# Winograd convolution on TensorE: rows stored without gaps, and one matmul for the 128 wide rows of two images

## The diff under test

The rows of the transformed tiles had a pitch of 58 elements (a zero on either side of 56 pixels), tile by tile; now the pitch is 57, so that one zero serves as the end of a row and the start of the next, and all rows of one Winograd point lie in one piece. A matmul reads that piece as one run, of 227 elements for four rows and 170 for three, and leaves one sum between rows that nothing uses; before it read 4 or 3 runs of 56. For the 128 wide outputs one matmul now reads two such runs, of image A and image B, into one PSUM bank: 454 or 340 columns. R keeps its two matmuls on the column halves, each of one run. A bank now belongs to a point rather than to a tile, so ScalarE's copies are of both images at one point. TensorE needs A and B together at the start of a step (apart from the very first). VectorE does `halve`, `rows` and `add_x` once for A and B together and once for R, and their place in its order moves: `halve` of A and B, and `rows` of R, come later. The differences are stored by row instead of by tile.

```diff
-WP = W + 2
+WP = W + 1
+
+CELLS = -(-(MAXT * POINTS * WP + 1) // 16) * 16
...
-        prod = sb("prod", [P, 3, STAGES, CHAINS, MAXT * W])
-        rest = sb("rest", [P, 3, CHAINS, MAXT * W])
-        part = sb("part", [P, 2, MAXT, OUT, W])
+        v = sb("v", [P, POINTS * MAXT * W])
+
+        va = sb("va", [P, 2, 2, 2, CELLS], F16)
+        vr = sb("vr", [P, 2, CELLS], F16)
+        st = sb("st", [P, 2, 2, 2, CELLS], F16)
+
+        prod = sb("prod", [P, STAGES, CHAINS, 2 * MAXT * W])
+        prod_r = sb("prod_r", [P, STAGES, CHAINS, MAXT * W])
+        rest = sb("rest", [P, CHAINS, 2 * MAXT * W])
+        rest_r = sb("rest_r", [P, CHAINS, MAXT * W])
+        part = sb("part", [P, 2 * MAXT, OUT, W])
...
+        def planes_of(cells, n):
+
+            return cells[:, 0:POINTS * n * WP].rearrange("p (r c) -> p r c", c=WP)[:, :, 1:WP]
...
-            def stage_of_products(stage, t, j):
+            def terms(stage, chain, parts, stacks):
+
+                s = CHAINS * stage + chain
+                for kx in range(KX):
+                    yield ua[:, 0, s, kx], parts(s, 0, kx)
+                    yield ua[:, 1, s, kx], parts(s, 0, kx)
+                    yield ua[:, 0, s, kx], parts(s, 1, kx)
+                for kx in range(KX):
+                    yield ur[:, s, kx], stacks(s, 0, kx)
+                yield ul[:, s], stacks(s, 0, KX - 1)
+                yield us[:, s], stacks(s, 1, 0)
+
+            def paired(stage, chain, j, images, start):
 
                 n, kp = TILES[j], j % 2
-                images = (t,) if t != R else (0, 1)
-                couts = slice(0, P) if t != R else slice(P, CH)
+                to = ps[:, chain, 0:2 * n * WP].rearrange("p (i c) -> p i c", i=2)[:, images, 0:n * WP - 1]
+                for i, (lhs, rows_) in enumerate(terms(
+                        stage, chain,
+                        lambda s, part, kx: va[:, kp, images, part, s * n * WP + kx:(s + 1) * n * WP + kx - 1],
+                        lambda s, which, kx: st[:, kp, images, which, s * n * WP + kx:(s + 1) * n * WP + kx - 1])):
+                    mm = nc.tensor.matmul(to, lhs[:, 0:P], rows_, start=(start and i == 0), stop=(i == TERMS - 1),
+                                          skip_group_check=not (start and stage == 0 and images.start == 0))
+                return mm
+
+            def single(stage, j):
+
+                n, kp = TILES[j], j % 2
                 for chain in range(CHAINS):
...
+                    sides = [terms(stage, chain,
+                                   lambda s, part, kx, i=i: va[:, kp, i, part,
+                                                               s * n * WP + kx:(s + 1) * n * WP + kx - 1],
+                                   lambda s, which, kx, i=i: st[:, kp, i, which,
+                                                                s * n * WP + kx:(s + 1) * n * WP + kx - 1])
+                             for i in (0, 1)]
+                    for i_term, both in enumerate(zip(*sides)):
+                        for i, (lhs, rows_) in enumerate(both):
+                            mm = nc.tensor.matmul(ps[i * REST:(i + 1) * REST, R_BANK + chain, 0:n * WP - 1],
+                                                  lhs[:, P:CH], rows_,
+                                                  start=(stage == 0 and i_term == 0), stop=(i_term == TERMS - 1),
+                                                  skip_group_check=stage > 0)
+                return mm
 
...
+                        if stage == 0:
+                            pe.wait_ge(low_ready[A], k + 1)
+                            pe.wait_ge(stacked[j % 2][0], STACK_INC * (2 * n + j // 2 + 1))
+                            if k:
+                                pe.wait_ge(low_ready[B], k + 1)
+                                pe.wait_ge(stacked[j % 2][1], STACK_INC * (2 * n + j // 2 + 1))
+                        if k == 0:
+                            pe.wait_ge(weights_ready, stage + 1)
+                        if (j, stage) == (2, 2) and not last:
+                            average(n + 1, 1)
+                        pe.wait_ge(copied[AB_X], STAGES * k + stage + 1)
+                        if k == 0 and stage == 0:
+                            paired(stage, AB_X, j, slice(0, 1), True)
+                            pe.wait_ge(low_ready[B], k + 1)
+                            pe.wait_ge(stacked[j % 2][1], STACK_INC)
+                            paired(stage, AB_X, j, slice(1, 2), False).then_inc(products, 1)
+                        else:
+                            paired(stage, AB_X, j, slice(0, 2), stage == 0).then_inc(products, 1)
+                        if (j, stage) == (2, 0) and not last:
+                            average(n + 1, 0)
+                        pe.wait_ge(copied[AB_Y], STAGES * k + stage + 1)
+                        paired(stage, AB_Y, j, slice(0, 2), stage == 0).then_inc(products, 1)
+                        pe.wait_ge(copied[R], STAGES * k + stage + 1)
+                        single(stage, j).then_inc(products, 1)
...
-            def copy_stage(stage, k, t, j):
-
-                n, c = TILES[j] * W, t // 2
-                act.wait_ge(products, STEP_PRODUCTS * k + 3 * stage + t + 1)
+                to = va[:, j % 2, t, 0] if t != R else vr[:, 0]
+                nc.scalar.mul(planes_of(to, n), v[:, 0:POINTS * n * W].rearrange("p (r c) -> p r c", c=W),
+                              rstd[:, par, t:t + 1]).then_inc(high_ready, 1)
+
+            def copy_stage(stage, k, slot, j):
+
+                n = TILES[j]
+                act.wait_ge(products, STEP_PRODUCTS * k + 3 * stage + slot + 1)
                 if stage == 0:
-                    act.wait_ge(halved, 3 * k + t + 1)
+                    act.wait_ge(halved, 2 * k + slot // 2 + 1)
                 else:
-                    act.wait_ge(rowed[t], k + 1)
-                nc.scalar.mul(prod[:, t, stage, :, 0:n], ps[:, CHAINS * t:CHAINS * (t + 1), 0:n], unscale[:, c:c + 1])\
-                  .then_inc(copied[t], 1)
+                    act.wait_ge(rowed[slot // 2], k + 1)
+                if slot != R:
+                    nc.scalar.mul(prod[:, stage, slot, 0:2 * n * W].rearrange("p (t c) -> p t c", c=W),
+                                  ps[:, slot, 0:2 * n * WP].rearrange("p (t c) -> p t c", c=WP)[:, :, 0:W],
+                                  unscale[:, 0:1]).then_inc(copied[slot], 1)
+                else:
+                    sums = ps[:, R_BANK:R_BANK + CHAINS, 0:n * WP].rearrange("p b (t c) -> p b t c", c=WP)
+                    nc.scalar.mul(prod_r[:, stage, :, 0:n * W].rearrange("p b (t c) -> p b t c", c=W),
+                                  sums[:, :, :, 0:W], unscale[:, 1:2]).then_inc(copied[R], 1)
...
+                by_row = lambda first: g[:, first:first + OUT * n].rearrange("p (t i) c -> p i t c", i=OUT)
+                nc.vector.tensor_tensor(diff[:, 0:OUT * n * W].rearrange("p (i t c) -> p i t c", i=OUT, c=W),
+                                        by_row(2), by_row(0), ALU.subtract).then_inc(diffed, 1)
...
+                nc.vector.scalar_tensor_tensor(planes_of(src[:, 1], n),
+                                               v[:, 0:POINTS * n * W].rearrange("p (r c) -> p r c", c=W),
+                                               rstd[:, par, t:t + 1], planes_of(src[:, 0], n),
+                                               ALU.mult, ALU.subtract).then_inc(low_ready[t], 1)
+
+            def finals(unit, j):
+
+                return (prod, rest, 2 * TILES[j]) if unit == PAIRED else (prod_r, rest_r, TILES[j])
+
+            def halve(k, unit, j):
+
+                held, half, tiles = finals(unit, j)
+                dve.wait_ge(copied[(AB_Y, R)[unit]], STAGES * k + 3)
+                nc.vector.scalar_tensor_tensor(half[:, :, 0:tiles * W], held[:, 0, :, 0:tiles * W], 2.0,
+                                               held[:, 1, :, 0:tiles * W], ALU.mult, ALU.subtract).then_inc(halved, 1)
+
+            def rows(k, unit, j):
+
+                held, half, tiles = finals(unit, j)
+                dve.wait_ge(copied[(AB_Y, R)[unit]], STAGES * k + 4)
+                dve.wait_ge(halved, 2 * k + unit + 3)
+                if unit == SINGLE:
+                    dve.wait_ge(finished[PAIRED], k + 1)
+                at = lambda src: src[:, 0:tiles * W].rearrange("p (t c) -> p t c", c=W)
+                plus1, minus2 = (at(held[:, 1, c]) for c in (0, 1))
+                plus0, minus5 = (at(held[:, 2, c]) for c in (0, 1))
+                minus1, plus2 = (at(half[:, c]) for c in (0, 1))
+                to = part[:, 0:tiles]
                 nc.vector.scalar_tensor_tensor(to[:, :, 0], plus2, 0.5, plus0, ALU.mult, ALU.add)
                 nc.vector.tensor_tensor(to[:, :, 1], minus2, minus1, ALU.add)
                 nc.vector.scalar_tensor_tensor(to[:, :, 2], plus2, 2.0, plus1, ALU.mult, ALU.add)
                 nc.vector.scalar_tensor_tensor(to[:, :, 3], minus5, 4.0, minus1, ALU.mult, ALU.add)\
...
```

(107 more changed lines are left out.)

31 lines of the change are left out of this document (9 added, 22 removed).

## The computation

```python
def _gn(v, G=32, eps=1e-5):
    B_, C_, H_, W_ = v.shape
    g = v.reshape(B_, G, C_ // G, H_, W_)
    m = jnp.mean(g, axis=(2, 3, 4), keepdims=True)
    s = jnp.var(g, axis=(2, 3, 4), keepdims=True)
    return ((g - m) / jnp.sqrt(s + eps)).reshape(v.shape)

# conv: 3 x 3, padding 1, stride 1, as patches times weights
out = jnp.einsum('bkl,ok->bol', cols, weight) + bias[None, :, None]

x = x + conv(_gn(x), L0_conv_weight, L0_conv_bias)
```

## Where the time went without the edit

| | |
|---|---|
| median of 3 runs | 1513.2 us (1512.68 to 1513.95) |
| profiled execution | 1511.88 us, span 1510.1 us |
| TensorE matmul busy | 1448.2 us (96%) |
| VectorE busy | 1373.5 us (91%) |
| ScalarE busy | 915.5 us (61%) |
| TensorE clock granted | 0.998 of full speed |
| chain that ended last | TensorE 83%, VectorE 9%, ScalarE 3% |

### Its profile

One profiled execution on the slowest core, in us unless ns is written; L12 is line 12 of the kernel. 1 busy time (PEld: TensorE's weight loads), 2 busy tenths in 40 slices (PEclk: granted clock), 3 DMA queues, 4 the chain that ended last, 5 costly groups with the idle time before them and its releaser, 6 DMA issues.

```text
span 1510.1 us, 50141 instructions
## 1 busy us (share of the span) xinstructions
PE 1448.2 (96%) x21648; PEld 1369.0 (91%) x21648; DVE 1373.5 (91%) x2804; ACT 915.5 (61%) x1538; POOL 91.2 (6%) x133
## 2 busy tenths in 40 slices
PE   1499999999999999999999999999999999999998
PEld 0399999999999999999999999999999999999997
DVE  7988989989898998989999898998989899898994
ACT  6275573846648475673947658485674947558332
POOL 1010010101001010010101001010000101001000
PEclk9999999999999999999999999999999999999999
DMA  6454738557385654738556374754728456474542
GB/s 183 125 146 120 224 106 231 133 160 204 78 239 132 187 153 129 228 89 239 144 162 183 93 229 127 206 147 133 229 71 259 132 163 173 116 217 117 132 111 87
DMA packets 85086, 239.31 MB, mean 158 GB/s; under 512 B 14720, under 2 KB 14848, under 8 KB 78720
## 3 DMA queue, kind: packets, MB, share of 16 engines
q1 hardware_dynamic: 84864, 236.10, 56.3%
HBM read 79.17 MB, written 77.07 MB: 103 GB/s over the span
## 4 chain that ended last, share of the span: by engine, by line
PE 83%; DVE 9%; ACT 3%; DMA 2%; issue 1%; SPq 1%; POOL 0%; ACTq 0%; DVEq 0%; POOLq 0%
PE ps L361 83%; DMA out<-xt 1%; DVE va L664 1%; DVE diff L625 1%; DVE xt L698 1%; ACT unread L426 1%; DVE v L651 1%; DVE vr L664 1%; DMA xt<-w_cols 1%; ACT va L479 0%; DVE v L654 0%; DVE rest L672 0%; DMA xt<-x 0%; DVE v L648 0%; ACT unread L410 0%
## 5 line engine op out<-in xcount | busy, mean ns | idle before, releaser
L361 PE MATMUL ps<-va,ua 128*128 128x224 f16 (+3 forms) x13824 | 1093.9, 249 | 19.9 <-DVE va L664 15.7
L361 PEld LDWEIGHTS ps<-va,ua 128*128 128x128 f16 (+1 forms) x13824 | 881.1, 102 | 89.3 <-issue 36.4
L491 ACT ACTIVATE prod<-ps,unscale 128x448 f32<-128x448 f32 (+1 forms) x576 | 325.5, 581 | 369.1 <-PE ps L361 365.2
L361 PE MATMUL ps<-st,ur 128*128 128x224 f16 (+3 forms) x4608 | 487.6, 248 | 0.0
L361 PEld LDWEIGHTS ps<-st,ur 128*128 128x128 f16 (+1 forms) x4608 | 312.8, 102 | 2.8
L361 PE MATMUL ps<-st,us 128*128 128x224 f16 (+3 forms) x1536 | 286.3, 247 | 0.0
L361 PE MATMUL ps<-st,ul 128*128 128x224 f16 (+3 forms) x1536 | 285.8, 247 | 0.0
L664 DVE SCALAR_TENSOR_TENSOR va<-v,rstd,va 128x1008 f16<-128x1008 f32 (+1 forms) x128 | 184.8, 1444 | 95.4 <-ACT va L479 95.2
L479 ACT ACTIVATE va<-v,rstd 128x1008 f16<-128x1008 f32 (+1 forms) x128 | 163.0, 1274 | 112.7 <-DVE v L656 112.6
L698 DVE SCALAR_TENSOR_TENSOR xt<-part,biases,xt 128x896 f32<-128x896 f32 (+1 forms) x192 | 197.4, 1028 | 0.1
L625 DVE TENSOR_TENSOR diff<-xt 128x896 f32<-128x896 f32 (+1 forms) x192 | 185.7, 967 | 0.2
(11 more groups left out here) (74 smaller groups left out, 638.1 us busy)
## 6 DMA issues: line engine op xcount, KB each, us to landing
xt<-x SPq DMA_DIRECT2D x32, 1232.0 KB, 8.9
st<-vr SPq DMA_DIRECT2D x192, 174.0 KB, 3.3
out<-xt SPq DMA_DIRECT2D x64, 448.0 KB, 4.9
st<-vr SPq DMA_DIRECT2D x192, 130.5 KB, 3.5
out<-xt SPq DMA_DIRECT2D x64, 336.0 KB, 4.3
xt<-x SPq DMA_DIRECT2D x32, 616.0 KB, 12.5
out<-xt SPq DMA_DIRECT2D x64, 224.0 KB, 3.0
st<-vr SPq DMA_DIRECT2D x64, 173.9 KB, 3.9
```

The costliest lines, as they stand in the source:

```text
L361: mm = nc.tensor.matmul(ps[at, CHAINS * t + chain, 0:n * W], lhs, tile_of(i, which, kx), start=(stage == 0 and i_term == 0), stop=(i_term ...
L491: nc.scalar.mul(prod[:, t, stage, :, 0:n], ps[:, CHAINS * t:CHAINS * (t + 1), 0:n], unscale[:, c:c + 1])\
```

## Forecast, written ahead of the run

TensorE was taken to bound the steady part; shorter matmuls would take 32 us off it, a few us would come back as its waits, leaving about 28 us: 1485 us, range 1466 to 1512.

## Measured

Run time went up by 1.5%.

The changed kernel takes 1535.54 us (median of four, 1534.14 to 1537.26) against 1513.24 us (1512.68 to 1513.95) in the same runs. The ratio is 1.015, 95% interval [1.0134, 1.0166].

The account below looks back on a forecast made before the run.

Parts of the forecast that it names:

- TensorE bounds the steady part.: Steady part: TensorE sets the time, busy in 399.6 of 400 us at full clock, VectorE in 371.6.
- The matmuls would save 32 us.: TensorE's matmuls: (4.7 + 3.6 + 2.0 + 1.5) ns x 2,688 takes 32 us off TensorE.
- the term for R: R's matmul pairs on TensorE: gain of some 2 ns with four rows and 1.5 ns with three.
- The share that was given to jumps between runs of 56: TensorE's matmuls: about 1.0 ns for each jump between runs, three or two of them, over the column time.
- VectorE's merged operations save some 0.3 us a step: VectorE: merged operations save some 0.3 us a step, but its order gets tighter.
- B's earlier deadline uses up the slack and costs a few us.: Step start: B is needed there, no longer 2.8 us in; a few us of gain return as TensorE's waits.
- The step that failed: VectorE's order: it gets tighter, with `halve` of both images ahead of the heavy stretch, part of a few us lost.
- The strongest way to the other side: TensorE's matmuls: excess is proportional to columns, so added columns cost 1.3% more of about 1,430 us: 1531 us; slower 0.13.

## Afterwards

### Why the prediction was wrong

The prediction was 1485 us, 28 us faster; the kernel became 22 us slower. **The main cause is the new place of two operations in VectorE's order.** With both put back and nothing else touched, the changed kernel took 1501.45 us for 1535.54: the order costs 34 us, and all the rest of the change gives 11. The same two moves alone in the kernel before made it 1532.86 us for 1512.42, so 20 of the 34 us come from the order by itself. The other 14 need the rest of the change beside it, most likely the earlier deadline of B (see below); no run takes them apart. The second reason for the miss is smaller: with the order put back the gain was still 11 us and not 28, as the matmuls saved less than forecast.

- **"TensorE bounds the steady part."** Right for the kernel before, where TensorE was busy in 399.6 of 400 us; but there was hardly anything to spare behind it. The engines wait for one another in a circle (VectorE makes B's rows, ScalarE their high part, VectorE the low part, and in the third step of an image pair the path goes on through the statistics, GpSimd and TensorE), and this circle was just a little shorter than TensorE's work, which a busy share of VectorE of 93% and of ScalarE of 64% does not show.
- **The matmuls would save 32 us.** The direction was right, the size was not. The prediction put 1.0 ns on each jump between runs and 2.3 ns on each matmul; with these two figures the term for R comes to 1.7 and 1.2 ns, not the 2 and 1.5 that it used, and the sum to 30 us. A paired matmul takes 194 and 146 ns where 192.5 and 145.0 were forecast; the matmuls of R, forecast at 2 and 1.5 ns less, gained about 1 ns (1.40 and 1.07 us for a chain before, 1.39 and 1.05 after). TensorE's stages save 18 us. The share that was given to jumps between runs of 56 was wrong: a single matmul of one run of 227 columns took 98.1 to 98.6 ns, where the two figures give 96.9, and four runs of 56 took 98.6. Removing the jumps pays the added columns and little more. With the order put back and each paired matmul issued as two, the kernel took 1508.46 us for 1501.45: 7 of the 11 us gained come from having half as many matmuls for A and B.
- **VectorE's merged operations save some 0.3 us a step.** Right: 25.6 us less busy in all, 0.4 us a step. With the late order it brought no gain that showed: the kernel before took 1532.86 us with it, the changed kernel 1535.54.
- **B's earlier deadline uses up the slack and costs a few us.** Right as a step, but it does not explain the loss by itself. TensorE did wait at the start of steps of four tiles, 15.2 us by the trace. With each step's first chain of matmuls made for image A alone and then for B alone, which puts the deadline 1.4 us later, the time fell by only 4.7 us, to 1530.87, and TensorE's waits at the statistics rose from 45.9 to 50.4 us. A lower clock and added matmuls hid a part of that gain; image pairs at full clock were 0.8 us shorter, an estimated 13 us in all. With the deadline kept and the order undone the waits at the starts shrank to 3.8 us, and the kernel was faster than before. The deadline costs much only where the late order makes B late.
- **The step that failed** is the one on VectorE's order. The prediction named `halve` of both images ahead of the heavy stretch and took it for part of a few us; it was worth 17.5 us. It did not see that `rows` of R moved as well, worth 16.5 us. That operation frees the buffer into which ScalarE copies R's stage 1 sums, and that copy stands in ScalarE's queue ahead of the high part of B. Moving `rows` behind the transform of B made ScalarE wait 107.4 us in 31 waits for it, where it had never waited, and `low` of B started 3.18 us behind the transform instead of 1.48.
- **The strongest way to the other side**, 1531 us, came near the measured time by luck, by a mechanism that did not happen: it had TensorE's work 1.3% longer by the added columns, but its stages became 1.3% shorter.

A part of what `rows` of R cost may have gone through GpSimd; what it is worth was not tried by itself. The statistics' spread was split in 1.3 us before (754.17 to 755.48) and in 1.7 us after (767.21 to 768.95), where the second of four small operations fell together with VectorE's `add_x` of R. That second operation took 874 ns in the mean of the changed kernel, and 232 ns both before the change and with `rows` of R put back alone. GpSimd's timeline, then VectorE's, of the changed kernel:

```profile
767.21 0.24 POOL L614 CAST pieces<-split_spread 128x4 bf16<-128x4 f32 x1 [19.30 <-ACT split_spread L499]
767.54 0.88 POOL L616 TENSOR_TENSOR remain<-split_spread,pieces 128x4 f32<-128x4 f32 x1
```

```profile
767.45 0.92 DVE L743 SCALAR_TENSOR_TENSOR xt<-part,biases,xt 128x672 f32<-128x672 f32 x1
```

The operation on four elements ends at 768.42, as VectorE's ends at 768.37; the same operation took 0.20 us before the change (at 754.44). The Trainium skill, in "SBUF — State Buffer", section "Who interferes with whom", states that a VectorE instruction with two inputs in SBUF contends with a GpSimd instruction that reads SBUF, as the second input comes through a shared read interface. This trace agrees: `add_x` reads two tiles in SBUF, and 0.88 us stand for 0.20.

The Trainium skill, in "TensorE: Matmul & The Clock Gate", section "Back-to-back issue gap", gives N / 2.4 + 2.5 ns for an isolated matmul. Here, with a weight load between any two, the traces have 5.1 ns over the columns at 454 (194.3 less 189.2), 4.7 at 340 and 3.5 to 4.0 at 227 in one run. What each matmul costs beyond its columns is larger than that 2.5 and than the prediction's 2.3 ns, and the measurement decides.

### What to carry to other kernels

When a change merges operations, the order that has to be rewritten is a change of its own: for each operation that moves, ask what buffer it frees, who waits for that buffer, and what stands behind the waiting instruction in that engine's queue. An engine that is busy 99% of the time can hide a circle of waits between the others that is nearly as long; look for the gaps in which an engine waits, and keep in them the work that needs nothing. Before judging a change by its time, put the order back and time it again: here that turned 1.5% slower into 0.8% faster.

### What the runs showed of the hardware

- A matmul that reads its columns in runs of 56 costs less than 1 ns over one that reads a single run with two or three columns more: 98.6 to 98.9 ns for 224 columns in four runs, 98.1 to 98.6 ns for 227 in one; 74.3 to 74.6 ns for 168 in three and 74.3 for 170 in one.
- One matmul of 454 columns in two runs, 194 ns, costs 3 ns less than two of 224 (197.2 ns).
- GpSimd's operations on four elements took from 0.19 to 3.98 us. The mean of one (`pieces<-remain,pieces`) was 1015 ns in the kernel before, 243 ns in the changed one and 2012 ns with the order put back, which was the fastest of all. In that last kernel TensorE did not wait for the long ones, so they cost nothing.
- With each step's first chain made for A alone and then for B, TensorE was granted half of its full clock for 3.4 to 6.8 us at three of its waits of 2.1 to 2.8 us; four other waits of 2.1 to 2.5 us had no such fall. Nine matmuls of 454 columns took 3.58 us at half the clock and 1.91 at the full one.
